# DLRM interaction kernel: the last tile gathered in units of 32 samples, its Grams placed between the third tile's layers, dense products reading a dense array laid out by columns

### Which function is being tuned?

```python
e = jnp.stack([tbl_0[ids[:, 0]], ..., tbl_25[ids[:, 25]]], axis=1)
combined = jnp.concatenate([e, r_dense_x[:, None, :]], axis=1)      # 512 x 27 x 128
interact = jnp.einsum('bfd,bgd->bfg', combined, combined)
z = interact[:, _TRIU_I, _TRIU_J]                                   # 351 pairs
h = jnp.concatenate([z, r_dense_x], axis=1)                         # 479
h = jnp.maximum(h @ W_top1 + b_top1, 0.0)                           # 512
h = jnp.maximum(h @ W_top2 + b_top2, 0.0)                           # 256
y = h @ W_top3
```

### What was edited?

The fourth tile is gathered otherwise. Three tables (the wide ones) are gathered whole as before; the other 16 are put together in one DRAM table, whose row numbers VectorE forms by adding each table's first row. For the fourth tile one gather takes 32 samples of four of these tables, so four gathers (three and the single-row transfers for the last) complete the 16 vectors of one unit. A unit's four gathered tiles are transposed as one chunk and copied to `xt` for its 32 samples. The steps from the third tile's Grams on follow a list, `TAIL`, on TensorE, VectorE and ScalarE alike: the fourth tile's first two Grams stand around the third tile's pair products, the next two around its layers 2 and 3. For this, layer 1 of the first three tiles has its four blocks in the two banks of `ps_m`, and of the fourth in `ps_m` and `ps_t`. The dense products read `dense_sb`, a separately loaded array whose columns are in the order in which they are used, instead of a strided part of `xt`, and no longer wait for a Gram's copies. The number of gathers, 75, and of matmuls stays.

```diff
+WHOLE_TILES = TILES - 1
+WIDE = 3
+STREAMED = GATHERED - WIDE
+FIRST_STREAMED = 1 + WIDE
...
+UNIT = P // UNITS
+BLOCKS = P // UNIT
+PER_UNIT = STREAMED // BLOCKS
...
+LAST_CHUNK = WHOLE_TILES * CHUNKS
+ALL_CHUNKS = LAST_CHUNK + 1 + UNITS
...
-TRANSPOSES = ((0, 1, 2, 4, 4, 4), (0, 1, 2, 4, 6, 6), (0, 1, 2, 3, 4, 6))
+TRANSPOSES = ((0, 1, 2, 4, 4, 4), (0, 1, 2, 4, 6, 6))
+TAIL = (("gram", 0), ("layer 3", 1), ("turn", 0), ("gram", 1), ("gram", 2), ("turn", 1), ("gram", 3), ("dense", 2),
+        ("turn", 2), ("gram", 4), ("pairs", 2), ("turn", 3), ("gram", 5), ("layer 2", 2), ("turn", 4), ("gram", 6),
+        ("layer 3", 2), ("gram", 7), ("dense", 3), ("pairs", 3), ("layer 2", 3), ("layer 3", 3))
...
+            if k > LAST_CHUNK:
+                first = WHOLE_TILES * P + (k - LAST_CHUNK - 1) * UNIT
+                return copy(xt[:, first:first + UNIT, FIRST_STREAMED:FIRST_HOT],
+                            ps_t[:, k % 2, :].rearrange("d (f s) -> d s f", s=UNIT))
...
-        def l1_block(n):
-
-            return ps_m[:, n, 0:P] if n < 2 else ps_g[:, 0, n - 2, 0:P]
+        def l1_block(t, n):
+
+            if t == TILES - 1:
+                return ps_m[:, n, 0:P] if n < 2 else ps_t[:, n - 2, 0:P]
+            return ps_m[:, n % 2, n // 2 * P:(n // 2 + 1) * P]
+
+        def opens_bank(t, n):
+
+            return t == TILES - 1 or n < 2
+
+        def l1_order(t):
+
+            return (0, 1, 2, 3) if t == TILES - 1 else (0, 2, 1, 3)
+
+        def l1_finished(t, n):
+
+            return t * N1 + (n + 1 if t == TILES - 1 else 2 + n % 2 * 2)
 
         def l2_block(m):
-            return ps_m[:, m, P:2 * P]
+            return ps_m[:, m, 2 * P:3 * P]
 
         l3_row = ps_m[0:1, 0, BANK - P:BANK]
 
...
+            for t in range(WHOLE_TILES):
                 for c in range(CHUNKS):
                     for f in chunk_slots(c):
-                        if f != DENSE and not singly(t, f):
+                        if FIRST_STREAMED <= f:
+                            if t == 0 and f == FIRST_STREAMED:
+                                pool.wait_ge(row_numbers_ready, 1)
                             pool.indirect_dma_start(
-                                out=rows[:, t, f, :], out_offset=None, in_=gathered_tables[f - 1],
-                                in_offset=bass.IndirectOffsetOnAxis(ap=ids_sb[:, t, f - 1:f], axis=0),
+                                out=rows[:, t, f, :], out_offset=None, in_=streamed_table,
+                                in_offset=bass.IndirectOffsetOnAxis(ap=row_numbers[:, t, f - FIRST_STREAMED:f - FIRST_STREAMED + 1], axis=0),
                             ).then_inc(rows_landed[t][c], 16)
+                        elif f != DENSE:
+                            pool.indirect_dma_start(
+                                out=rows[:, t, f, :], out_offset=None, in_=wide_tables[f - 1],
+                                in_offset=bass.IndirectOffsetOnAxis(ap=wide_ids[:, t, f - 1:f], axis=0),
+                            ).then_inc(rows_landed[t][c], 16)
+            t = WHOLE_TILES
+            for f in range(1, FIRST_STREAMED):
+                pool.indirect_dma_start(
+                    out=rows[:, t, f, :], out_offset=None, in_=wide_tables[f - 1],
+                    in_offset=bass.IndirectOffsetOnAxis(ap=wide_ids[:, t, f - 1:f], axis=0),
+                ).then_inc(wide_landed, 16)
+            for u in range(UNITS):
+                for k in range(PER_UNIT - 1 if u == UNITS - 1 else PER_UNIT):
+                    at = u * PER_UNIT + k
+                    pool.indirect_dma_start(
+                        out=rows[:, t, FIRST_STREAMED + at, :], out_offset=None, in_=streamed_table,
+                        in_offset=bass.IndirectOffsetOnAxis(ap=row_numbers[:, t, at:at + 1], axis=0),
+                    ).then_inc(unit_landed[u], 16)
 
...
+                if k > LAST_CHUNK:
+                    t, u = WHOLE_TILES, k - LAST_CHUNK - 1
+                    s = range(FIRST_STREAMED + u * PER_UNIT, FIRST_STREAMED + (u + 1) * PER_UNIT)
+                    if u == UNITS - 1:
+                        pe.wait_ge(unit_landed[u], 16 * (PER_UNIT - 1))
+                        pe.wait_ge(singly_landed, 16 * P)
+                    else:
+                        pe.wait_ge(unit_landed[u], 16 * PER_UNIT)
+                elif k == LAST_CHUNK:
+                    t, s = WHOLE_TILES, range(FIRST_STREAMED)
+                    pe.wait_ge(wide_landed, 16 * WIDE)
+                else:
+                    t, c = divmod(k, CHUNKS)
+                    s = chunk_slots(c)
...
+            def gram(n):
+
+                t, u = divmod(n, UNITS)
+                if u == 0 and t % (TILES // 2) == 0:
+                    pe.wait_ge(pads_zeroed, 1 + t // (TILES // 2))
+                if n == 0:
+                    pe.wait_ge(hot_xt_act, (HOT + 1) // 2)
+                    pe.wait_ge(hot_xt_dve, HOT // 2)
+                if t == WHOLE_TILES:
+                    pe.wait_ge(xt_dve, chunks_to(LAST_CHUNK + 1 + u, 0))
+                    pe.wait_ge(xt_act, chunks_to(LAST_CHUNK + 1 + u, 1))
+                elif u == 0:
+                    pe.wait_ge(xt_dve, chunks_to((t + 1) * CHUNKS - 1, 0))
+                    pe.wait_ge(xt_act, chunks_to((t + 1) * CHUNKS - 1, 1))
+                if n >= 2:
+                    pe.wait_ge(z_dve, n - 1)
+                    pe.wait_ge(z_act, n - 1)
+                for g in range(GPU):
+                    b = t * P + (u * GPU + g) * GROUP
+                    at = (g % GPB) * GROUP * COLS
+                    last = pe.matmul(ps_g[0:GRAM_ROWS, n % 2, g // GPB, at:at + GROUP * COLS],
+                                     vectors[:, b * ROWS:b * ROWS + GRAM_ROWS], xt[:, b:b + GROUP, 0:COLS], start=True, stop=True)
+                last.then_inc(gram_done, 1)
+
+            def layer_1_dense(t):
+
+                if t == 0:
+                    pe.wait_ge(w1_landed, 32)
+                    pe.wait_ge(dense_t_landed, 16)
+                else:
+                    pe.wait_ge(h2_act, t * N2)
+                    pe.wait_ge(y_dve, t)
+                for n in range(N1):
+                    pe.matmul(l1_block(t, n), w1d_sb[:, n * P:(n + 1) * P], dense_sb[:, t * P:(t + 1) * P],
+                              start=opens_bank(t, n), stop=False, skip_group_check=True)
+
+            def layer_1_pairs(t):
+
+                def pairs(n, c):
+
+                    return pe.matmul(l1_block(t, n), w1p_sb[:, c, n * P:(n + 1) * P], z[:, t % 2, c, :],
+                                     start=False, stop=(c == FOLDS - 1), skip_group_check=True)
+
+                pe.wait_ge(z_dve, (t + 1) * UNITS)
+                pe.wait_ge(z_act, (t + 1) * UNITS)
+                for n in l1_order(t):
+                    for c in range(FOLDS, FOLDED):
+                        pairs(n, c)
+                pe.wait_ge(folded, (t + 1) * UNITS)
+                for n in l1_order(t):
+                    for c in range(FOLDS):
+                        last = pairs(n, c)
+                    last.then_inc(l1_done, 1)
+
...
             for k in range(CHUNKS, EARLY):
                 transpose_chunk(k)
-            for t in range(TILES):
-
-                if t == TILES - 1:
-                    layer_3(t - 1)
...
+            for t in range(2):
                 for u in range(UNITS):
...
+                    gram(t * UNITS + u)
+                    if u == 0 and t == 1:
+                        layer_3(0)
                     for k in transposes_after(t, f"unit {u}"):
                         transpose_chunk(k)
-
...
-                dense = xt[:, t * P:(t + 1) * P, DENSE].rearrange("d (g q) -> d q g", q=GROUP)
...
-                pe.wait_ge(z_dve, (t + 1) * UNITS - 1)
-                pe.wait_ge(z_act, (t + 1) * UNITS - 1)
-                for n in range(N1):
-                    pe.matmul(l1_block(n), w1d_sb[:, n * P:(n + 1) * P], dense, start=True, stop=False)
...
+                layer_1_dense(t)
+                layer_1_pairs(t)
                 for k in transposes_after(t, "layer 1"):
                     transpose_chunk(k)
-
...
+                layer_2(t)
                 for k in transposes_after(t, "layer 2"):
                     transpose_chunk(k)
-            layer_3(TILES - 1)
+            for step, i in TAIL:
+                if step == "gram":
+                    gram(2 * UNITS + i)
+                elif step == "turn":
+                    transpose_chunk(LAST_CHUNK + i)
+                elif step == "dense":
+                    layer_1_dense(i)
+                elif step == "pairs":
+                    layer_1_pairs(i)
+                elif step == "layer 2":
+                    layer_2(i)
+                else:
+                    layer_3(i)
 
...
+            dve.wait_ge(ids_landed, 16)
+            dve.tensor_tensor(row_numbers[:], streamed_ids[:, 0], streamed_ids[:, 1], ALU.add).then_inc(row_numbers_ready, 1)
...
-            move_y(TILES - 1)
+            for step, i in TAIL:
```

(155 more changed lines are left out.)

19 lines of the change are left out of this document (7 added, 12 removed).

### What did one profiled run look like?

The page is one execution under the profiler, slowest core; times in us unless marked ns, Lnnn a source line. Parts: engine busy times, 40 slices in busy tenths (PEclk is TensorE's granted clock), DMA queues, the critical chain, the costliest instruction groups (busy, mean ns, idle before and its releaser), DMA issues.

```text
span 122.6 us, 2479 instructions
## 1 busy us (share of the span) xinstructions
PE 106.9 (87%) x724; PEld 94.9 (77%) x724; DVE 81.3 (66%) x198; ACT 78.3 (64%) x197; POOL 76.0 (62%) x82
## 2 busy tenths in 40 slices
PE   6969999959999896729999969999948999787993
PEld 6938878838877785719998969998938998777790
DVE  6499989999985279783206998217997112899411
ACT  4499999998993579571136995147992052897031
POOL 6888787888787877777787878777787830000000
PEclk9999999999999999995899999999997799999999
DMA  2986547257894211212121212121121210000000
GB/s 47 292 187 210 166 104 217 78 178 195 301 361 108 65 49 55 62 45 64 44 68 49 66 44 65 44 62 55 44 65 47 65 51 0 0 0 0 5 0 1
DMA packets 5960, 10.90 MB, mean 89 GB/s; under 512 B 2454, under 2 KB 3607, under 8 KB 5818
## 3 DMA queue, kind: packets, MB, share of 16 engines
q1 hardware_dynamic: 3532, 5.80, 16.2%
q0 software_dynamic: 2400, 4.92, 14.2%
q10 hardware_dynamic: 14, 0.01, 0.1%
HBM read 10.73 MB, written 0.00 MB: 88 GB/s over the span
## 4 chain that ended last, share of the span: by engine, by line
POOL 55%; issue 18%; PE 15%; DVE 8%; DMA 2%; POOLq 1%; ACT 0%; DVEq 0%
POOL rows L305 53%; DVE z L233 7%; PE ps_m L419 4%; PE ps_g L419 3%; PE ps_m L446 3%; DMA rows<-tbl_dram,ids_sb 2%; PE ps_g L402 2%; PE ps_t L363 1%; POOL xt L299 1%; POOLq L115 1%; PE ps_m L347 1%; PE ps_g L425 1%; PE ps_m L425 1%; DVE z L476 1%; ACT h L600 0%
## 5 line engine op out<-in xcount | busy, mean ns | idle before, releaser
L305 POOL DMA_INDIRECT rows<-tbl_dram,ids_sb x75 | 74.0, 987 | 22.7 <-issue 22.7
L233 DVE COPY z<-ps_g 32x56 f32<-32x56 f32 x128 | 32.5, 254 | 13.1 <-PE ps_g L402 11.4
L233 ACT COPY z<-ps_g 32x56 f32<-32x56 f32 (+1 forms) x128 | 32.6, 255 | 9.3 <-PE ps_g L402 7.5
L402 PE MATMUL ps_g<-xt 128*123 128x112 f32 x256 | 30.4, 273 | 1.4 <-DVE z L233 1.1
L402 PEld LDWEIGHTS ps_g<-xt 128*123 128x123 f32 x256 | 28.6, 187 | 2.9 <-DVE z L233 2.0
L499 DVE TENSOR_TENSOR onehot<-ps_g,codes_sb 125x1024 fp32r<-125x1024 f32 (+1 forms) x14 | 20.2, 1483 | 1.6 <-PE ps_g L321 1.6
L363 PE MATMUL ps_t<-ident,rows 128*128 128x128 f32 x80 | 12.7, 277 | 8.9 <-DMA rows<-tbl_dram,ids_sb 8.9
L363 PEld LDWEIGHTS ps_t<-ident,rows 128*128 128x128 f32 x80 | 9.3, 141 | 11.3 <-DMA rows<-tbl_dram,ids_sb 10.5
L339 PE MATMUL ps_m<-onehot,hi 125*128 125x512 f32 x56 | 15.2, 409 | 1.1 <-ACT hi L553 1.1
L568 ACT ACTIVATE distance<-ps_g,codes_sb 125x512 f32<-125x512 f32 x21 | 13.1, 721 | 1.9 <-PE ps_g L321 1.8
L339 PE MATMUL ps_m<-onehot,lo 125*128 125x512 f32 x56 | 13.9, 390 | 0.0
(11 more groups left out here) (36 smaller groups left out, 85.4 us busy)
## 6 DMA issues: line engine op xcount, KB each, us to landing
table<-tbl_dram SPq DMA_DIRECT2D x7, 448.0 KB
rows<-tbl_dram SPq DMA_DIRECT2D x128, 0.5 KB
rows<-tbl_dram,ids_sb POOLq DMA_INDIRECT x75, 2.5
w1p_sb<-w_pairs_dram SPq DMA_DIRECT2D x1, 1024.0 KB, 7.6
w_sb<-w_dram SPq DMA_DIRECT2D x1, 512.0 KB
table<-tbl_dram SPq DMA_DIRECT2D x7, 52.0 KB
rows<-r_dense_x_dram SPq DMA_DIRECT2D x1, 256.0 KB, 5.3
w1d_sb<-w_dense_dram SPq DMA_DIRECT2D x1, 256.0 KB, 4.6
```

Of the source, the lines that this page charges most:

```text
L233: last = copy(dst, src)
L305: pool.indirect_dma_start(out=rows[:, t, f, :], out_offset=None, in_=gathered_tables[f - 1], in_offset=bass.IndirectOffsetOnAxis(ap=ids_sb ...
L402: last = pe.matmul(ps_g[0:GRAM_ROWS, n % 2, g // GPB, at:at + GROUP * COLS], vectors[:, b * ROWS:b * ROWS + GRAM_ROWS], xt[:, b:b + GROUP, ...
```

### How long did it take before?

| | |
|---|---|
| device time, median of 3 executions | 124.37 us (124.37 to 124.49) |
| the profiled execution | 124.43 us, span 122.6 us, granted TensorE clock 0.972 |
| busy: PE, DVE, ACT, POOL | 106.9, 81.3, 78.3, 76.0 us |
| gathers (line 305) | 75, mean 987 ns, idle 22.7 us before them in all, put down to issue |
| Gram copies on VectorE (line 233) | 128, mean 254 ns, eight to a unit |
| fold of a unit (line 476) | 0.27 us |
| a transposed chunk, and layer 3, on the chain | 0.44 us, 0.39 to 0.53 us |
| start of Grams of tiles 3 and 4 | 81.54 us, 102.50 us |

### Faster or slower?

Run time went down by 3.7%.

The changed kernel takes 119.87 us (median of four executions, 119.79 to 120.22), the kernel before beside it 124.43 us (124.37 to 124.74). The ratio is 0.9634, 95% interval 0.9608 to 0.9660: 4.56 us less. The profiled execution took 120.22 us, span 118.4 us.

What follows compares the result with a forecast made beforehand. Bound in the last 30 us first by gathers, then by TensorE and evictions alone: 14.7 us of work from 92.4 us plus 2.5 us eviction, 4.55 us less, 119.8 us; with the clock dip 120.3 us, range 118.5 to 122.0.

Steps and rivals of the forecast that it cites:

- The main cause: Last tile: its second and third units' Grams can stand between the third tile's layers; pair products 4.55 us earlier.
- The landing stays: Gathers: all 75 stay, and the last still lands at about 101.1 us.
- The sum: TensorE from 92.4 us: chunks 1.3, Grams 7.3, pair products 3.7, layers 1.9 and 0.5; 14.7 us, ending at 107.1 us.
- The eviction: After the last Gram, with fold and third tile's output on VectorE: 2.5 us, pair products at 109.6 instead of 114.15 us.
- The feared waits at the last tile's Grams: Slower case: TensorE waits 2.3 us at each of four later evictions, giving back 4.55 us; 124.9 us; slower: chance 0.04.
- What starts that sum: Before the fourth tile's second unit, complete at 92.4 us: a TensorE gap of 1 to 1.7 us stays.
- The clock: TensorE behind the gap before the second unit's rows: dip of 1.5 us work, counted a little over a third; hence 120.3 us.
- The rival reading: Follow-up rival, kernel before with eight products: a good part of the gain is clock; 1.5 us less or more, under 123 us.
- The dense products: Dense products: whatever contiguous reading saves lies under a wait or an eviction.

### Why was the prediction right?

**The main cause.** The gain is the place of the last tile's Grams (the products of each sample's vectors with each other), between the third tile's layers instead of behind them. With that order alone undone, and units, dense array and layer blocks kept, the kernel was as slow as the one before (ratio 1.0013, 0.9956 to 1.0070; four of its ten executions took 124.18 to 124.92 us, the other six about 126 us). In the old order TensorE waits behind 92 us for the copies of the third tile's last Gram, for the last rows, and then for the copies of the last tile's Grams: with 0.46 us ahead of them 5.96 us in all, at the full clock. In the new order the last tile's chunks and Grams alternate with the third tile's layers, TensorE was busy for 14.80 of 14.80 us from 92.7 us on, and 1.75 us of waits were left. The last tile's pair products start at 109.90 instead of 114.15 us.

**The landing stays.** The prediction held the 75 gathers and their end fixed: a gather is one transfer of 128 rows, started by GpSimd. The last one starts at 98.8 us, before at 98.6 us. Right.

**The sum.** It put 14.7 us of TensorE work behind 92.4 us, the last Gram's end at 107.1 us and the last tile's pair products at 109.6 us. Measured: 92.71 to 107.5 us, 14.8 us, and 109.90 us. Its 119.8 us without a fall of the clock met the measured 119.87 us. The eviction (the copies and the fold that bring the last Gram out of its bank), 2.5 us forecast, took 2.4 us. The feared waits at the last tile's Grams did not come: TensorE waited ahead of none of the four.

**What starts that sum.** The prediction took the landing of the rows of the second unit (32 samples of the last tile) as the start, with 1 to 1.7 us of idle time before it. That wait did not come: TensorE arrived at 92.71 us by itself, having started the third tile's Grams at 82.67 us, 1.13 us later than before. Of that, 0.35 us is that the rows it had waited for landed later (73.86, not 73.51 us), and 0.78 us that its work up to the Grams took 8.81 instead of 8.03 us, with the clock at 0.59 for 4 us. The landing, at about 92.6 us (last gather of the unit at 90.0 us, and 2.6 us), happened to lie in the same place. That the number came out at this step was luck, as the reason was only half true. When 24 unused products delayed the third tile's Grams by 2.04 us, the last pair products came 1.82 us later and the kernel took 121.7 us: TensorE's backlog binds when it is the later of the two. Whether the landing binds when TensorE comes early was not shown by any run: with 12 unused products it came at 92.51 us, no earlier than the landing.

**The clock.** The prediction added 0.5 us for a fall behind that wait. There was no wait and no fall there, which is why 119.87 lies below the 120.3 us named. It had also priced such a fall at 1.5 us of TensorE's work; the one at 92.3 us measured 0.96 us, by the run told next. The rival reading, that the gain is the clock fall at 92.3 us gone, fails: with eight unused products in the wait of the kernel before, the clock stayed full, the stretch shortened from 10.17 to 9.21 us, and yet the last tile's Grams started only 0.32 us earlier and the time was the same (ratio 1.0025, 0.9988 to 1.0062). The kernel before at a mean clock of 0.985 or 0.986, as high as the changed kernel's 0.986, took 124.11 to 124.66 us in eight executions. Of the 0.96 us that the clock gave, the eight products, ending 0.64 us behind the rows' landing, took the greater part back; without that, the last rows, landing at about 101.1 us where TensorE would have come at 100.4 us, would have held it. That bounds the price of this fall at about 0.4 us, an estimate from these times.

On these falls, the Trainium skill's page "TensorE: Matmul & The Clock Gate", in its section "HAM oscillation — how this bites in real kernels", tells of kernels whose short bursts of matmuls between waits for DMA start anew at the low clock; the traces agree, with the clock at 0.59 to 0.63 behind single waits for rows of 2.07, 2.11 and 3.02 us and full behind waits of 0.59 and 0.94 us. A wait of 1.87 us for copies brought one as well, with the old order put back. Three waits close together (1.84, 1.10 and 1.12 us before 55 us in the kernel before; 1.77, 0.82 and 1.32 us in the changed one) brought a fall in the first case and none in the second.

**The dense products.** The prediction held that whatever contiguous reading saves lies under a wait or an eviction. For the last tile that is so: behind them TensorE still waited 0.84 us. For the third tile it is not: they take 0.90 us contiguous and 1.73 us strided, in a stretch in which TensorE waits for nothing. Over the stretch from the third tile's first Gram to the last pair products, the execution with the strided form took 0.4 us more (27.64 against 27.23 us); the rest of the 0.83 us came back in steps that are the same in both, so this is no clean price. In the whole kernel this was not seen: with strided dense products it took 119.60 us, ratio 0.9605 (0.9554 to 0.9657). So the gain does not need the contiguous form. The strided columns lie 512 bytes apart; the Trainium skill's page "Advanced Engine Details and Errata", section SBUF Cachelines, says that accesses that each fall on another 16-byte line pay a penalty, and the trace agrees, with the same products at nearly half the speed.

**Not settled.** No run took the units of 32 samples away with the new order kept. That they are needed is argued from the landing of the last rows at about 101.1 us, ahead of which no Gram of a tile gathered whole could start, and not shown. The new blocks of layer 1 let the Grams be moved and gained nothing while the old order stood; no run took them away alone.

### What carries over to other kernels?

When the last tile's stages alternate between one engine's products and another's copies, put its first stages between the earlier tile's layers, and cut its inputs so that they land in the order of use: here neither landing in pieces nor a full clock gained anything until the order of the products used it. Add up the work of the engine that the new order makes the busy one, from the earliest moment at which both its inputs and the engine itself are free; the landing alone is half of that bound. Time saved ahead of a fixed landing is given back there, so price a clock fall by the wait that ends behind it.

### What was not expected of the hardware?

Coming early to a wait can bring a fall of the clock behind it, so that the execution that was ahead falls behind. Two executions show it whose programs are the same up to 90 us, the kernel before and the kernel before with eight unused products at 91 us. In the first the clock was at 0.60 of full speed from 55 to 59 us, TensorE then waited 0.94 us for rows ahead of 73.51 us, went on at the full clock and started the third tile's Grams at 81.54 us:

```profile
55.00:59.00 4.00, 4.00 (x21) 3.97 (x21) 1.41 (x2) 0.38 (x1) 3.09 (x4) 0.60 0.20 55
...
73.51 0.66 PE L363 MATMUL ps_t<-ident,rows 128*128 128x128 f32 x4 [0.94 <-DMA rows<-tbl_dram,ids_sb]
...
81.54 1.87 PE L402 MATMUL ps_g<-xt 128*123 128x112 f32 x16
```

In the second the clock was full from 52 to 62 us. TensorE came earlier and waited 2.07 us ahead of 73.55 us, ran at 0.60 of full speed for 4 us (1.2 GHz for most of it, 2.4 GHz being full), and started the same Grams at 82.64 us, 1.10 us later.

A fall costs what lies behind it. At 92.3 us in the kernel before it cost 1 us of TensorE's time, of which the last rows' landing would have taken back all but some 0.4 us. In the trace with the old order put back it came at 113.9 us, behind a wait of 1.87 us and ahead of products that nothing follows but the end: the last pair products took 5.3 us there (114.19 to 119.49) and 3.7 us in the changed kernel (109.90 to 113.57).
